# Attention start-up and order of steps: separate waits for q and norms, key and query loads on two queues, sums before the second split, eight spare products

## Chip, cores and metric

One core of a Trainium2 chip runs the whole kernel. The metric is device time in microseconds (us), the median of the runs; lower is better. Engines: PE is TensorE, PEld its weight loads, DVE is VectorE, ACT is ScalarE, POOL is GpSimd, SP is SyncE, which here issues most transfers.

## What is computed

The input x has 8 batches of 512 tokens of width 256. Per batch: layer norm, token attention, a residual, channel attention, a residual, then a mixture of eight experts over all tokens. The part around the change is the token attention:

```python
qk = (x @ Wqk).reshape(b, n, H, dh).transpose(0, 2, 1, 3)     # 16 heads of 16
dot = jnp.einsum('bhnd,bhmd->bhnm', qk, qk)
q2 = jnp.sum(qk * qk, axis=-1)
logits = (2.0 * dot - q2[..., :, None] - q2[..., None, :]) / math.sqrt(dh) * tau
attn = jax.nn.softmax(logits, axis=-1)
```

Keys and queries are the same matrix q, and the logits also need the sums of squares q2 (the norms).

## The kernel before

Scores are computed as one product over 102 rows: q is split into three bf16 parts (so that bf16 products keep nearly full precision), the norms likewise. Six pairings of q's parts fill 96 rows of the operands OPA (keys) and OPB (queries), and norms beside ones fill six more. The rows get there by way of memory: `store` (L361) writes the three parts of one half of q (8 heads) to `q_parts`, `store_norms` (L368) writes `norm_parts`, and `load` (L372) brings them back in the order that the operands need. There are four groups of four heads; `load_keys` (L317) issues four transfers for a group and `load_queries` (L325) seven, all counted on `op_loaded[g]`, on which TensorE waits before a group's first score product. All stores count on one semaphore, `q_written`: a batch's loads wait for all seven of its stores.

Each engine runs its own program, in order, over the same hand-written timetable. A lap has 16 positions; in the lap of batch b each engine does the two score units of the position (`att`: scores on TensorE, exponentials on ScalarE), then the steps that POST_AT (batch b - 1, after its attention), LATE_AT (batch b - 2: end of the block, router), EARLY_AT (batch b + 2: first statistics) and PRE_AT (batch b + 1: what attention needs) list there, in this order, then `att_end` (products with the values). Two laps without scores come first, for batches 0 and 1.

The steps of PRE_AT, of which most engines have a share: `xt0`, `xt1` transpose the normalized input; `qk0`, `qk1` project the halves of q (TensorE L991), copy them (ScalarE L518, L519) and square them (GpSimd L428); `split0`, `split1` split a half into parts (VectorE L690 to L694); `sq` sums the squares on TensorE (L1000) into the PSUM bank PA, and VectorE copies the sums to NF (L701) and splits them into NP (L703 to L709); SP's `sq` does the stores and the loads of groups 0 and 1. `v0` and `v1` project the values (TensorE L1010, ScalarE's copy L529). Groups 2 and 3 are loaded by SP at position 0 of the next lap.

At position 6 the timetable lists `split1`, then `sq`:

```python
PRE_AT = {0: ['xt0'], 1: ['xt1'], 2: ['qk0'], 3: ['qk1'], 4: ['split0'], 6: ['split1', 'sq'], 14: ['v0'], 15: ['v1']}
```

PA is shared with the late steps. `z3t0` at position 7 (TensorE L1121) transposes the router's input into it, and before that waits in `others_emptied` (L332) until the next batch's sums have left PA:

```python
                pe.wait_ge(pre_free, PRE_USES * (b + BEHIND) + 5)
```

The fifth signal of a batch is that of the copy to NF. This wait stands in the laps of batches 2 to 6.

For batch 0 alone, the queries of group 0 are issued on ScalarE's queue: its step `sq` (L534) waits for all stores and then for a memset by GpSimd, and issues seven transfers; only after them does ScalarE come to `v0`. TensorE's program begins with a wait for the constants (`v_loaded`); its first work is `xt0` of batch 0.

Of the kernel before, what the change touches and what calls it, by code (L numbers as in the profile page):

```python
# [16 lines left out]
P = 128  # L17
C = N // P
KC = D // P
# [21 lines left out]
BEHIND = 3  # L41
BANK = POST_USES // 2
LOADS = 16 * 11
STORES = 16 * (3 * KC + 1)


CONST = {}
# [17 lines left out]


EARLY_AT = {8: ['norm1'], 9: ['z1']}
PRE_AT = {0: ['xt0'], 1: ['xt1'], 2: ['qk0'], 3: ['qk1'], 4: ['split0'], 6: ['split1', 'sq'], 14: ['v0'], 15: ['v1']}
# [89 lines left out]
def program(nc, x, weights, vecs, consts, experts1, experts2, out):  # L158
# [11 lines left out]
    with outer:  # L170
# [115 lines left out]
        q_written = sem("q_written")  # L286
        op_loaded = [sem(f"op_loaded{g}") for g in range(GROUPS)]
        s_full, e_ready, pv_done, po_read = sem("s_full"), sem("e_ready"), sem("pv_done"), sem("po_read")
        on_ready, otn_ready, z2_ready, x2t_ready = sem("on_ready"), sem("otn_ready"), sem("z2_ready"), sem("x2t_ready")
# [24 lines left out]
            first = g % 2 * 4  # L314
            return tile[:, g // 2, :].rearrange("p (h n) -> p h n", h=H // KC)[:, first:first + 4]

        def load_keys(eng, g):  # L317

            a, first = operand(OPA, g), g % 2 * 4
            v = qs[g // 2].rearrange("k d h n -> (k d) h n")[:, first:first + 4]  # L320
            for at, parts in ((0, 3), (3, 2), (5, 1)):
                eng.dma_start(a[DH * at:DH * (at + parts)], v[0:DH * parts]).then_inc(op_loaded[g], 16)
            eng.dma_start(a[6 * DH:6 * DH + 3], ns[:, 4 * g:4 * g + 4, :]).then_inc(op_loaded[g], 16)

        def load_queries(eng, g):  # L325

            o, first = operand(OPB, g), g % 2 * 4
            for at, part in ((5, 2), (4, 1), (3, 1), (2, 0), (1, 0), (0, 0)):
                eng.dma_start(o[DH * at:DH * at + DH], qs[g // 2][part][:, first:first + 4]).then_inc(op_loaded[g], 16)
            eng.dma_start(o[6 * DH + 3:6 * DH + 6], ns[:, 4 * g:4 * g + 4, :]).then_inc(op_loaded[g], 16)  # L330

        def others_emptied(pe, b):  # L332
# [16 lines left out]
        def sync_program(sp):  # L349
            xv = x.rearrange("(b p c) e -> b p c e", p=P, c=C)  # L350
            sp.dma_start(X[:, 0:C, :], xv[0]).then_inc(x_loaded, 16)
            sp.dma_start(VV[:, :], vecs).then_inc(v_loaded, 16)
            sp.dma_start(KT[:, :], consts).then_inc(v_loaded, 16)
            wview = weights.rearrange("p (w k n) -> p w k n", w=6, k=KC)
            sp.dma_start(WA[:, :, :, :], wview[:, 0:2]).then_inc(w_loaded, 16)
            sp.dma_start(WB[:, :, :, :], wview[:, 2:6]).then_inc(w_rest, 16)
            for b in range(1, B):
                sp.dma_start(X[:, C * b:C * b + C, :], xv[b]).then_inc(x_rest, 16)
            sp.wait_ge(setup_pool, 6)

            def store(b, m):  # L361
                wait_alone(sp, qp_ready, KC * b + m + 1, alone)
                for g in (2 * m, 2 * m + 1):
                    at_least(sp, op_loaded[g], LOADS * b)
                for k in range(3):
                    sp.dma_start(qs[m][k].rearrange("d h n -> h d n"), QP[:, m, k, :]).then_inc(q_written, 16)

            def store_norms(b):  # L368
                at_least(sp, np_ready, b + 1)
                sp.dma_start(ns.rearrange("x h n -> h x n"), NP[:, :, :]).then_inc(q_written, 16)  # L370

            def load(b, m):  # L372

                wait_alone(sp, q_written, STORES * (b + 1), alone)
                at_least(sp, s_full, UNITS * b - UNITS // 2 * (1 - m))
                for g in (2 * m, 2 * m + 1):
                    load_keys(sp, g)
                    if not (isinstance(b, int) and b == 0 and g == 0):
                        load_queries(sp, g)

            def clear(b):

                sp.dma_start(rows.rearrange("(e b p r) f -> b p e (r f)", e=NE, b=B, p=P)[ds(b, 1)]
                             .rearrange("a p e f -> (a p) e f"),
                             ZERO[:, :].unsqueeze(1).to_broadcast([P, NE, C * ROW])).then_inc(rows_clear, 16)

            def att(b, par, pos, first):
                if pos == 0:
                    load(b, 1)
                if pos == 9:  # L390
                    clear(b)

            do = {"att": att}

            def sq(b, par):
                store(b, 0)
                store(b, 1)
                store_norms(b)
                load(b, 0)
            do["sq"] = sq  # L400
            return do
# [83 lines left out]
        def scalar_program(act):  # L485
# [25 lines left out]
            def qk(m):  # L511
                def step(b, par):

                    take(b, 2 + m)
                    at_least(act, sq_ready, KC * b)
                    at_least(act, qp_ready, KC * b)
                    at_least(act, q_written, STORES * b)
# [21 lines left out]
            do["sq"] = sq  # L539

            def ontok(b, par):
                for m in range(KC):
# [72 lines left out]
        def vector_program(dve):  # L615
# [289 lines left out]
        def tensor_program(pe):  # L905
            t = nc.tensor
            ident = const("ident")
            pe.wait_ge(v_loaded, 32)

            def give(b, j):  # L910

# [224 lines left out]
            def prefix(b, par):  # L1136
# [7 lines left out]

        tables = (RI, WI, OK, DUMP, FE)
        mix.close()
        begun = dict(begun_ready=begun_ready, pre_full=pre_full, pre_free=pre_free, q_written=q_written, s_full=s_full,
                     rows_clear=rows_clear, pv_done=pv_done, po_read=po_read, late_free=late_free)
        apart = ExitStack()
        with apart:  # L1150
# [209 lines left out]
def stage2(nc, made, tables, tables_ready, const, rows, ys, experts1, experts2, begun):  # L1360
# [65 lines left out]
    def sync(sp):  # L1426
        sp.wait_ge(begun["begun_ready"], 1)
        sp.wait_ge(begun["pre_full"], PRE_USES * B)
        sp.wait_ge(begun["q_written"], STORES * B)
        for t in range(NUNITS):  # L1430
            if t == BEGUN:
                sp.wait_ge(tables_ready, 1)
            row = nc.sync.value_load(WI[0:1, t:t + 1], min_val=0, max_val=(NE - 1) * P)
            if t >= 1:
                sp.wait_ge(b1_ready, t)
                sp.wait_ge(w1_lo, PIECES * t)
            sp.dma_start(WG1[:, :], experts1[bass.ds(row, P), :]).then_inc(w1_loaded, 16)
            if t == 0:
                sp.wait_ge(begun["s_full"], UNITS * B)
                sp.wait_ge(begun["rows_clear"], 16 * B)  # L1440
            if t >= 1:
                sp.wait_ge(b2_ready, t)
                sp.wait_ge(w2_lo, PIECES * t)
            sp.dma_start(WG2[:, :], experts2[bass.ds(row, P), :]).then_inc(w2_loaded, 16)

    def gpsimd(pool, do):
# [3 lines left out]
        def gather_rows(t):  # L1450
            if t == 0:
                pool.wait_ge(begun["begun_ready"], 1)
                pool.wait_ge(begun["pre_full"], PRE_USES * B)
                pool.wait_ge(begun["q_written"], STORES * B)
            if t == 1:
                pool.wait_ge(begun["rows_clear"], 16 * B)
            if t == BEGUN:
# [58 lines left out]
    def scalar(act, do):  # L1516
# [36 lines left out]
            a.copy(region(0, j), PH[:, u % BANKS, :]).then_inc(h_hi, 1)  # L1553

        def unit0(*_):
            act.wait_ge(begun["q_written"], STORES * B)
# [374 lines left out]
```

## Time and profile before

| | us |
|---|---|
| median of 3 runs (1199.58 to 1200.95) | 1200.26 |
| profiled execution, its time | 1197.19 |
| profiled execution, its span | 1195.4 |
| PE busy | 1051.1 (88%) |
| ACT busy | 719.6 (60%) |
| DVE busy | 636.1 (53%) |
| POOL busy | 388.1 (32%) |

The page also gives the granted TensorE clock (0.961 in the mean of the span; 1.0 is the 2.4 GHz level, 0.5 the 1.2 GHz level) and the share of the 16 DMA engines' time in use. Busy shares are means over stages: scores begin some 37 us after the start and the experts' products follow from about 560 us, so what a single wait is worth is read in its own stage, in the timelines and tables of waits. In a timeline a row is a run of like instructions: start, length from the first start to the last end, engine, line of the program, operation, output and inputs, count; in brackets the idle time ahead of it on its engine and what ended it.

### The profile page before, as it was taken

What the parts mean: (1) busy time and instruction counts of PE and PEld (TensorE: products, weight loads), DVE (VectorE), ACT (ScalarE), POOL (GpSimd) and SP (SyncE); (2) the same over time, 40 slices, a digit from 0 to 9 for tenths busy, and PEclk for the clock granted to TensorE, in tenths of its full rate; (3) what the DMA queues carried; (4) which work ended last, traced back from release to release, by engine and by line L of the source; (5) the groups of instructions that cost most, each with busy time, mean ns of one, the idle gap of its engine ahead of it and who ended that gap; (6) DMA issues with size and microseconds to landing.
All of it is one profiled execution on the core that took longest, in us unless ns stands there. A gap on an engine that the chain in (4) does not pass through costs nothing. (4 is left out here: it accounts for less than half of the span.)

```text
span 1195.4 us, 18206 instructions
## 1 busy us (share of the span) xinstructions
PE 1051.1 (88%) x6204; PEld 732.8 (61%) x6204; DVE 636.1 (53%) x1844; ACT 719.6 (60%) x1106; POOL 388.1 (32%) x353
## 2 busy tenths in 40 slices
PE   3899989998999899997698775999999999988976
PEld 1334545544454454553488665888888888978962
DVE  5225273453635544344684468555565655658727
ACT  1697766665666666675454543566565665667715
POOL 5011022302323040222354215434434344343315
PEclk9899999999999999998899888999999999989889
DMA  7682706253161632732332222443344433446546
GB/s 262 125 238 62 235 29 225 78 181 124 45 234 51 212 91 79 247 133 89 132 112 89 76 76 67 161 141 124 129 126 141 145 125 124 138 155 196 172 170 269
DMA packets 48973, 167.68 MB, mean 140 GB/s; under 512 B 10160, under 2 KB 16688, under 8 KB 42864
## 3 DMA queue, kind: packets, MB, share of 16 engines
q1 hardware_dynamic: 38122, 136.94, 34.3%
q0 software_dynamic: 10560, 29.14, 7.9%
q8 instruction: 53, 0.87, 0.3%
q10 hardware_dynamic: 198, 0.41, 0.2%
q14 instruction: 40, 0.33, 0.1%
HBM read 102.74 MB, written 63.70 MB: 139 GB/s over the span
## 5 line engine op out<-in xcount | busy, mean ns | idle before, releaser
L583 ACT ACTIVATE E<-PS,VV 128x1024 f32<-128x1024 f32 x256 | 271.5, 1119 | 62.2 <-PE PS L960 56.8
L1698 PE MATMUL PH<-XP,W1P 128*128 128x512 f32 (+1 forms) x1104 | 238.0, 374 | 25.1 <-DVE XP L1622 16.3
L1726 PE MATMUL PY<-W2P,HP 128*128 128x256 f32 x1872 | 242.9, 287 | 11.9 <-issue 9.2
L1726 PEld LDWEIGHTS PY<-W2P,HP 128*128 128x128 f32 x1872 | 230.2, 192 | 15.7 <-issue 12.9
L1698 PEld LDWEIGHTS PH<-XP,W1P 128*128 128x128 f32 x1104 | 190.4, 197 | 63.4 <-DVE XP L1622 18.4
L1639 DVE TENSOR_TENSOR HP<-PH,HP 128x512 fp32r<-128x512 f32 x156 | 107.3, 691 | 108.6 <-ACT HP L1553 96.9
L1548 ACT ACTIVATE PH<-PH,B 128x512 f32<-128x512 f32 (+1 forms) x184 | 107.5, 596 | 70.4 <-PE PH L1698 56.7
L960 PE MATMUL PS<-OPB,OPA 102*128 102x512 bf16 x512 | 138.8, 389 | 8.6 <-ACT E L583 5.1
L943 PE MATMUL PO<-E,VA 128*32 128x512 f32 x1024 | 146.3, 622 | 0.0
L1471 POOL DMA_INDIRECT choice_rows<-Y,DI x78 | 78.3, 1004 | 179.1 <-DVE Y L1596 162.1
L960 PEld LDWEIGHTS PS<-OPB,OPA 102*128 102x128 bf16 x512 | 38.0, 98 | 154.8 <-ACT E L583 65.8
L1539 ACT CAST W2P<-WG 128x512 fp32r<-128x512 f32 x92 | 56.4, 620 | 125.8 <-PE PY L1726 114.2
L452 POOL DMA_INDIRECT expert_rows<-PAY,SLOT x64 | 63.3, 990 | 173.7 <-issue 88.3
L1633 DVE TENSOR_TENSOR W2P<-WG,W2P 128x512 fp32r<-128x512 f32 x92 | 70.8, 779 | 79.5 <-ACT W2P L1539 67.6
L1553 ACT CAST HP<-PH 128x512 fp32r<-128x512 f32 x156 | 91.6, 587 | 4.9
L1464 POOL DMA_INDIRECT XG<-expert_rows,RI x78 | 81.1, 1040 | 32.1 <-issue 23.0
L1482 POOL TENSOR_TENSOR BW<-WG,G 128x1024 f32<-128x1024 f32 (+1 forms) x23 | 45.5, 1978 | 90.9 <-DVE DI L1618 90.8
L1628 DVE TENSOR_TENSOR W1P<-WG,W1P 128x512 fp32r<-128x512 f32 x92 | 60.1, 691 | 11.5 <-ACT W1P L1532 9.3
L1046 PE MATMUL PB<-WB,OTN 128*128 128x256 f32 x256 | 58.8, 383 | 0.2 <-issue 0.2
L803 DVE TENSOR_TENSOR X<-PB,X 128x512 f32<-128x512 f32 x16 | 11.0, 689 | 85.1 <-PE PB L1046 85.1
L1046 PEld LDWEIGHTS PB<-WB,OTN 128*128 128x128 f32 x256 | 47.4, 190 | 11.6 <-issue 5.8
L1532 ACT CAST W1P<-WG 128x512 fp32r<-128x512 f32 x92 | 52.7, 624 | 0.0
(240 smaller groups left out, 1265.7 us busy)
## 6 DMA issues: line engine op xcount, KB each, us to landing
expert_rows<-ZERO SPq DMA_DIRECT2D x8, 4160.0 KB, 12.5
WG<-experts SPq DMA_DIRECT2D x23, 1152.0 KB
WG<-experts SPq DMA_DIRECT2D x23, 1028.0 KB
OPB<-q_parts SPq DMA_DIRECT2D x186, 64.0 KB
YC<-choice_rows SPq DMA_DIRECT2D x8, 1024.0 KB, 13.4
q_parts<-QP SPq DMA_DIRECT2D x48, 128.0 KB
OPA<-q_parts SPq DMA_DIRECT2D x32, 192.0 KB
X<-x SPq DMA_DIRECT2D x8, 512.0 KB, 11.2
```

The costliest lines, as they stand in the source:

```text
L583: a.activation(E[:, s % 2, h, :, :], PS[:, u % 2, :, :], ACT.Exp, scale=vec("tau_t")[:, 4 * (s // 2) + h:4 * (s // 2) + h + 1]).then_inc(e ...
L943: i = t.matmul(PO[32 * h:32 * h + 32, :], VA[:, par, 2 * jp + jc, 4 * g + h, :], E[:, s % 2, h, jc, :], start=(jp == 0 and jc == 0), stop= ...
L960: ins = t.matmul(PS[:, u % 2, jc, :], OPA[0:KA, m, key:key + P], OPB[0:KA, m, hh * N:hh * N + N], start=True, stop=True)
L1046: ins = t.matmul(ps[:, c * D:c * D + D], lhs[:, k, cc * P:cc * P + P], rhs(k), start=(k == 0), stop=(k == KC - 1))
L1464: g.indirect_dma_start(out=XG[:, t % 2, i, :], out_offset=None, in_=rows, in_offset=IND(ap=RI[:, b // HALVES, b % HALVES:b % HALVES + 1], ...
L1471: g.indirect_dma_start(out=ys, out_offset=IND(ap=DI[:, t % 2, i:i + 1], axis=0), in_=Y[:, t % 2, i, :], in_offset=None).then_inc(y_sent[t ...
L1548: last = a.activation(r, r, ACT.Gelu_apprx_tanh, bias=B1[:, n * j + k:n * j + k + 1])
L1553: a.copy(region(0, j), PH[:, u % BANKS, :]).then_inc(h_hi, 1)
L1633: v.tensor_tensor(piece(W2P[:, 1, :], q), piece(WG2, q), piece(W2P[:, 0, :], q).bitcast(f32), ALU.subtract).then_inc(w2_lo, 1)
L1639: v.tensor_tensor(region(1, j), PH[:, u % BANKS, :], region(0, j).bitcast(f32), ALU.subtract).then_inc(h_lo, 1)
L1698: last = m.matmul(PH[:, u % BANKS, at:at + w], W1P[:, a, k * HID + c * P:k * HID + c * P + P], XP[:, o, k, 0:w], start=(k == 0 and (a, o) ...
L1726: last = m.matmul(PY[:, i, :], HP[:, a, at:at + P], W2P[:, o, c * D:(c + 1) * D], start=(c == 0 and (a, o) == terms[0] and i % 2 == 0), st ...
```

## The change

- The semaphore `q_written` is replaced by three: `q_stored[0]` and `q_stored[1]` for the halves of q, and `n_stored` for the norms. Loads of q wait for their half alone, and the transfer of norms, last in each load, waits for `n_stored`. `store_norms` waits until the loads of the batch before are done, and VectorE does not overwrite NP before the norms of the batch before are stored.
- At position 6, `sq` stands ahead of `split1`. VectorE follows this order in every lap. In SP's step the norms' store stands between the two halves' stores.
- Batch 0, group 0: the queries are issued by SP, between the norms' store and the store of the second half; the keys by ScalarE's queue, after the copy of v1.
- TensorE begins with eight products of the 128 x 128 identity with itself, into the bank PO, which the first value product overwrites.

```diff
-STORES = 16 * (3 * KC + 1)
+PARTS = 16 * 3
+SPARE = 8
-PRE_AT = {... 4: ['split0'], 6: ['split1', 'sq'], 14: ['v0'], 15: ['v1']}
+PRE_AT = {... 4: ['split0'], 6: ['sq', 'split1'], 14: ['v0'], 15: ['v1']}
-        def load_keys(eng, g):
+        def load_keys(eng, b, g):
...
                 eng.dma_start(a[DH * at:DH * (at + parts)], v[0:DH * parts]).then_inc(op_loaded[g], 16)
+            eng.wait_ge(n_stored, 16 * (b + 1))
             eng.dma_start(a[6 * DH:6 * DH + 3], ns[:, 4 * g:4 * g + 4, :]).then_inc(op_loaded[g], 16)
...
             def store_norms(b):
-                at_least(sp, np_ready, b + 1)
-                sp.dma_start(ns.rearrange("x h n -> h x n"), NP[:, :, :]).then_inc(q_written, 16)
+                wait_alone(sp, np_ready, b + 1, alone)
+                for g in range(GROUPS):
+                    at_least(sp, op_loaded[g], LOADS * b)
+                sp.dma_start(ns.rearrange("x h n -> h x n"), NP[:, :, :]).then_inc(n_stored, 16)
             def load(b, m):
-                wait_alone(sp, q_written, STORES * (b + 1), alone)
+                wait_alone(sp, q_stored[m], PARTS * (b + 1), alone)
                 at_least(sp, s_full, UNITS * b - UNITS // 2 * (1 - m))
                 for g in (2 * m, 2 * m + 1):
-                    load_keys(sp, g)
                     if not (isinstance(b, int) and b == 0 and g == 0):
-                        load_queries(sp, g)
+                        load_keys(sp, b, g)
+                        load_queries(sp, b, g)
...
             def sq(b, par):
                 store(b, 0)
+                store_norms(b)
+                if isinstance(b, int) and b == 0:
+                    sp.wait_ge(q_stored[0], PARTS)
+                    load_queries(sp, b, 0)
                 store(b, 1)
-                store_norms(b)
                 load(b, 0)
...
                     a.copy(VA[:, par, 2 * i:2 * i + 2, :, 0:DH],
                            PA[:, :].rearrange("p (c h d) -> p c h d", c=2, h=H)).then_inc(pre_free, 1)
+                    if isinstance(b, int) and b == 0 and i == 1:
+                        act.wait_ge(q_stored[0], PARTS)
+                        load_keys(act, b, 0)
-            def sq(b, par):
-                if isinstance(b, int) and b == 0:
-                    act.wait_ge(q_written, STORES)
-                    act.wait_ge(setup_pool, 6)
-                    load_queries(act, 0)
...
                 dve.wait_ge(pre_free, PRE_USES * b + 5)
+                at_least(dve, n_stored, 16 * b)
                 pre.did(v.tensor_copy(NP[:, 0, :], NF[:, 0, :]))
...
             pe.wait_ge(v_loaded, 32)
+            for _ in range(SPARE):
+                t.matmul(PO[:, 0:P], ident, ident, start=True, stop=True)
```

The other waits on `q_written` (ScalarE before it overwrites q's parts, and SP, GpSimd and ScalarE at the start of the experts' stage, L1429 and later) become waits on the three semaphores with the same meaning.

## Rows read from the trace of the kernel before

**Rows 1.** Window: us; PE, PEld, DVE, ACT, POOL busy (count); clock, DMA share, GB/s.

```profile
100.00:300.00 200.00, 183.95 (x1033) 96.76 (x1032) 93.35 (x339) 131.09 (x165) 42.45 (x42) 0.98 0.42 135
```

**Rows 2.** Waits of TensorE, 174 to 535 us: us in total, times, longest.

```profile
PE PA L1121 <- DVE NF L701: 10.5, 4, 2.6
...
PE PA L1121 <- issue: 2.6, 1, 2.6
```

**Rows 3.** Timeline of TensorE, lap of batch 2: start us, us, what [idle before].

```profile
169.98 0.59 PE L1000 MATMUL PA<-SQ,KT 128*16 128x512 f32 x1
...
171.37 1.04 PE L960 MATMUL PS<-OPB,OPA 102*128 102x512 bf16 x4
174.99 0.65 PE L1121 MATMUL PA<-KT,PAY 128*128 128x128 f32 x4 [2.58 <-DVE NF L701]
...
177.44 1.04 PE L1063 MATMUL PB<-KT,ON 128*128 128x128 f32 x8
```

**Rows 4.** Timeline of VectorE, the same stretch.

```profile
171.11 1.37 DVE L756 TENSOR_SCALAR ON<-X,MV,SM 128x256 f32<-128x256 f32 x4
...
174.18 0.67 DVE L701 COPY NF<-PA 16x512 f32<-16x512 f32 x1
...
186.26 0.19 DVE L838 TENSOR_REDUCE R<-PA 128x4 f32<-128x32 f32 x1 [6.88 <-PE PA L1131]
```

**Rows 5.** Timeline of ScalarE, the same stretch.

```profile
172.01 2.12 ACT L583 ACTIVATE E<-PS,VV 128x1024 f32<-128x1024 f32 x2 [1.48 <-PE PS L960]
```

**Rows 6.** Timeline of TensorE, the same step in the lap of batch 5.

```profile
391.70 0.81 PE L1121 MATMUL PA<-KT,PAY 128*128 128x128 f32 x4 [2.65 <-DVE NF L701]
...
395.74 1.04 PE L1063 MATMUL PB<-KT,ON 128*128 128x128 f32 x8
```

**Rows 7.** Window behind that wait (columns as in the first group).

```profile
391.70:394.80 3.10, 3.10 (x14) 0.84 (x15) 3.00 (x7) 0.59 (x1) 0.00 (x0) 0.56 0.40 128
```

**Rows 8.** Timeline of all engines, the start of the kernel.

```profile
1.67 0.43 SPq L353 DMA_DIRECT2D KT<-consts  x1
...
10.02 1.09 PE L980 MATMUL PA<-KT,Z 128*128 128x128 f32 x4 [10.02 <-DVE Z L676]
...
13.50 3.52 POOL L420 MEMSET VA<- 128x4096 f32 x1
...
19.08 1.17 POOL L428 TENSOR_TENSOR SQ<-QF 128x512 f32<-128x512 f32 x1 [0.73 <-ACT QF L518]
...
19.55 1.89 PE L1000 MATMUL PA<-SQ,KT 128*16 128x512 f32 x4 [1.16 <-ACT QP L519]
...
20.90 3.94 SPq L366 DMA_DIRECT2D q_parts<-QP  x6
...
22.51 0.67 DVE L701 COPY NF<-PA 16x512 f32<-16x512 f32 x1
...
23.23 1.99 PE L1010 MATMUL PA<-WA,XT 128*128 128x256 f32 x8 [1.80 <-DVE NF L701]
...
25.53 0.34 SPq L370 DMA_DIRECT2D norm_parts<-NP  x1
...
27.84 2.76 ACTq L329 DMA_DIRECT2D OPB<-q_parts  x6
27.90 1.26 SPq L322 DMA_DIRECT2D OPA<-q_parts  x3
...
31.28 0.59 ACT L529 COPY VA<-PA 128x512 f32<-128x512 f32 x1 [11.78 <-issue]
...
31.92 3.78 PE L1010 MATMUL PA<-WA,XT 128*128 128x256 f32 x8 [6.69 <-ACT VA L529]
...
36.88 1.89 PE L960 MATMUL PS<-OPB,OPA 102*128 102x512 bf16 x4 [1.19 <-DMA OPB<-norm_parts]
```

**Rows 9.** DMA issues: KB each, median us from issue to landing.

```profile
KT<-consts SPq DMA_DIRECT2D x1, 609.0 KB, 5.8
```

**Rows 10.** Window of the first loads of operands; last two columns DMA share, GB/s.

```profile
28.00:37.00 9.00, 3.90 (x9) 2.64 (x10) 1.46 (x5) 1.17 (x2) 1.35 (x1) 0.62 0.95 183
```

More of the change, by code:

```diff
@@ L67 @@
 EARLY_AT = {8: ['norm1'], 9: ['z1']}
-PRE_AT = {0: ['xt0'], 1: ['xt1'], 2: ['qk0'], 3: ['qk1'], 4: ['split0'], 6: ['split1', 'sq'], 14: ['v0'], 15: ['v1']}
+PRE_AT = {0: ['xt0'], 1: ['xt1'], 2: ['qk0'], 3: ['qk1'], 4: ['split0'], 6: ['sq', 'split1'], 14: ['v0'], 15: ['v1']}
 POST_AT = {2: ['residual', 'untok0'], 3: ['untok1'], 4: ['ontok'], 5: ['proj'], 6: ['z2'], 8: ['x2t'], 9: ['qkc'], 10: ['gram'],
@@ L285, in program @@
         post_free = [sem("post_free0"), sem("post_free1")]
-        q_written = sem("q_written")
+        q_stored, n_stored = [sem("q_stored0"), sem("q_stored1")], sem("n_stored")
         op_loaded = [sem(f"op_loaded{g}") for g in range(GROUPS)]
@@ L322, in load_keys, with load_queries @@
                 eng.dma_start(a[DH * at:DH * (at + parts)], v[0:DH * parts]).then_inc(op_loaded[g], 16)
+            eng.wait_ge(n_stored, 16 * (b + 1))
             eng.dma_start(a[6 * DH:6 * DH + 3], ns[:, 4 * g:4 * g + 4, :]).then_inc(op_loaded[g], 16)
-        def load_queries(eng, g):
+        def load_queries(eng, b, g):
             o, first = operand(OPB, g), g % 2 * 4
@@ L329, in load_queries @@
                 eng.dma_start(o[DH * at:DH * at + DH], qs[g // 2][part][:, first:first + 4]).then_inc(op_loaded[g], 16)
+            eng.wait_ge(n_stored, 16 * (b + 1))
             eng.dma_start(o[6 * DH + 3:6 * DH + 6], ns[:, 4 * g:4 * g + 4, :]).then_inc(op_loaded[g], 16)
@@ L365, in store @@
                 for k in range(3):
-                    sp.dma_start(qs[m][k].rearrange("d h n -> h d n"), QP[:, m, k, :]).then_inc(q_written, 16)
+                    sp.dma_start(qs[m][k].rearrange("d h n -> h d n"), QP[:, m, k, :]).then_inc(q_stored[m], 16)
             def store_norms(b):
-                at_least(sp, np_ready, b + 1)
-                sp.dma_start(ns.rearrange("x h n -> h x n"), NP[:, :, :]).then_inc(q_written, 16)
+                wait_alone(sp, np_ready, b + 1, alone)
+                for g in range(GROUPS):
+                    at_least(sp, op_loaded[g], LOADS * b)
+                sp.dma_start(ns.rearrange("x h n -> h x n"), NP[:, :, :]).then_inc(n_stored, 16)
             def load(b, m):
-                wait_alone(sp, q_written, STORES * (b + 1), alone)
+                wait_alone(sp, q_stored[m], PARTS * (b + 1), alone)
                 at_least(sp, s_full, UNITS * b - UNITS // 2 * (1 - m))
                 for g in (2 * m, 2 * m + 1):
-                    load_keys(sp, g)
                     if not (isinstance(b, int) and b == 0 and g == 0):
-                        load_queries(sp, g)
+                        load_keys(sp, b, g)
+                        load_queries(sp, b, g)
             def clear(b):
@@ L516, in step @@
                     at_least(act, qp_ready, KC * b)
-                    at_least(act, q_written, STORES * b)
+                    at_least(act, q_stored[m], PARTS * b)
                     a.copy(QF[:, m, :], bank(b, 2 + m)).then_inc(qf_ready, 1)
@@ L530, in step @@
                            PA[:, :].rearrange("p (c h d) -> p c h d", c=2, h=H)).then_inc(pre_free, 1)
+                    if isinstance(b, int) and b == 0 and i == 1:
+                        act.wait_ge(q_stored[0], PARTS)
+                        load_keys(act, b, 0)
                 return step
             do["v0"], do["v1"] = vv(0), vv(1)
-            def sq(b, par):
-                if isinstance(b, int) and b == 0:
-                    act.wait_ge(q_written, STORES)
-                    act.wait_ge(setup_pool, 6)
-                    load_queries(act, 0)
-            do["sq"] = sq
             def ontok(b, par):
@@ L1146, in program @@
         mix.close()
-        begun = dict(begun_ready=begun_ready, pre_full=pre_full, pre_free=pre_free, q_written=q_written, s_full=s_full,
+        begun = dict(begun_ready=begun_ready, pre_full=pre_full, pre_free=pre_free, q_stored=q_stored, n_stored=n_stored, s_full=s_full,
                      rows_clear=rows_clear, pv_done=pv_done, po_read=po_read, late_free=late_free)
@@ L1428, in sync @@
         sp.wait_ge(begun["pre_full"], PRE_USES * B)
-        sp.wait_ge(begun["q_written"], STORES * B)
+        for m in range(KC):
+            sp.wait_ge(begun["q_stored"][m], PARTS * B)
+        sp.wait_ge(begun["n_stored"], 16 * B)
         for t in range(NUNITS):
@@ L1453, in gather_rows @@
                 pool.wait_ge(begun["pre_full"], PRE_USES * B)
-                pool.wait_ge(begun["q_written"], STORES * B)
+                for m in range(KC):
+                    pool.wait_ge(begun["q_stored"][m], PARTS * B)
+                pool.wait_ge(begun["n_stored"], 16 * B)
             if t == 1:
@@ L1555, in unit0 @@
         def unit0(*_):
-            act.wait_ge(begun["q_written"], STORES * B)
+            for m in range(KC):
+                act.wait_ge(begun["q_stored"][m], PARTS * B)
+            act.wait_ge(begun["n_stored"], 16 * B)
             bias(0)
```

## Prediction, made before the changed kernel was run

> **What bounds the kernel now.** I read the page first, then windows, waits and timelines of the stages that the edit touches. In the attention stage TensorE is busy 183.95 of 200 us and ScalarE, second, 131.09 [rows 1], so TensorE sets the pace and each of its idle stretches is time of the kernel. The table of its waits names one that the change touches: 10.5 us in four waits on NF, VectorE's copy of the sums of squares, and a fifth wait of 2.6 us before the same line put down to "issue" [rows 2]. Five such waits is what the code asks for: the transposes `z3t0` of the laps of batches 2 to 6 wait until NF has emptied the PSUM bank PA. One lap shows why NF is late. The sums leave TensorE at 169.98 + 0.59 = 170.57, the last score product at 172.41, and TensorE then stands until 174.99 [rows 3]. VectorE ends `z2` at 172.48, but copies NF only at 174.18 [rows 4]: in between it splits the second half of q, which stands ahead of the sums in its order. The scores' exponentials keep ScalarE busy to 174.13 [rows 5].
>
> Such a wait has a second price. From the transposes to the next step, L1063, TensorE took 177.44 - 174.99 = 2.45 us in the lap of batch 2 [rows 3] and 395.74 - 391.70 = 4.04 us in that of batch 5 [rows 6], where the granted clock averaged 0.56 [rows 7]: it had fallen to the 1.2 GHz level in the wait, and rose to 2.4 GHz again after some 3 us of work. Three of the five waits ended so (batches 3, 5 and 6), at about 1.59 us each.
>
> At the start, TensorE's first score product runs at 36.88, released by the last load of OPB [rows 8]. Behind that stands a line: norms stored at 25.53, all stores landed at 27.84, then ScalarE's queue issues the queries and SP's the keys. ScalarE sits in that issue until 31.28, so the copy of v0 and with it TensorE's v1 come late, and v1 runs at the low level (3.78 us against 1.99 for the same eight products [rows 8]).
>
> **The change, part by part.**
>
> *Sums ahead of the second split, in every batch.* VectorE executes the same nine instructions in another order. NF can start when `z2` ends, 172.48 in place of 174.18 [rows 4], since the sums were there at 170.57 [rows 3]. So each wait shrinks by 1.70, to about 0.9 us: 5 x 1.70 = **8.5 us**. Nothing is given back behind it: z3t0 needs neither a new exponential nor `z2`; the split, the norms' split and the statistics behind them end when they end now; and VectorE is then idle 6.88 us before its next input [rows 4]. The store of the second half moves behind the norms, but its loads belong to the next lap.
>
> *The clock after these waits.* A wait of 0.9 us leaves TensorE busy on both sides. No wait that short precedes a fall in the rows I read, so I take the three falls as gone: 3 x 1.59 = **4.7 us**. Bounds: one of them saved, 1.6; if runs without this profile have all five, 8.0.
> The Trainium skill ("TensorE: Matmul & The Clock Gate", section "HAM oscillation — how this bites in real kernels") describes a kernel whose every wait between bursts of products puts the array back to half rate. Here only three of five did; by that rule the term would be 8.0 and the sum 3.3 us larger.
>
> *The eight spare products.* KT lands about 1.67 + 5.8 = 7.5 [rows 8, 9]. Four 128 x 128 products took 1.09 at 10.02 (the low level: the same form takes 0.65 at 174.99 [rows 3, 8]), so eight take 2.2 and end at 9.7, inside TensorE's first idle 10.02 us. Were KT 2 us later, they would cost up to 2 us. What they can give is an earlier rise of the clock. GpSimd's squares stand behind its memset of VA, which ends at 17.02 whatever TensorE does; two squares of about 1.1 then end at 19.3 rather than 20.25 [rows 8]. So 0 to 1.0; I take 0.8, as the work that preceded the rise begins 2.5 us earlier.
>
> *The first operands.* The sums leave TensorE at 21.44, and NF waited until 22.51 for the split [rows 8]: 1.0 us is gained. The norms' chain takes 25.53 - 22.51 = 3.0, so the norms go out at 24.5, and at 23.7 with the spare products' 0.8. The first three stores are issued from 20.90 at 3.94 / 6 = 0.66 each; a store lands 2.3 after its issue begins (25.53 to 27.84 [rows 8]), so q's first half is in memory at 20.90 + 1.3 + 2.3 - 0.8 = 23.7, as the norms go out. SP then issues the queries from about 24.1 to 26.9 (six in 2.76 [rows 8]) and their norms to 27.2; the second half's store follows (its split now ends after the norms', at about 25.6) and then group 1's loads. ScalarE no longer issues ahead of v0: v0's products begin after NF's copy, at 21.4, and take 1.99, its copy 0.59; v1, with so short a gap, takes 1.99 too; its copy ends at about 26.7, and the keys are issued to about 28.5 (1.26 on SP, somewhat more on ScalarE's queue, and their norms).
> When do they land? Over 28 to 37 the DMA share was 0.95 at 183 GB/s [rows 10], 1647 kB; groups 0 and 1 are 4 x 406 = 1624 kB (96 rows of 4 x 512 two-byte values, and three of norms). So loads of this shape ran at 183 GB/s, and the first product waited for nearly all of it. Now 406 kB of queries, 393 of store and 406 of keys are on the way before it: 1205 kB / 183 GB/s = 6.6 us, beginning about 1.2 after the first issue: 24.1 + 1.2 + 6.6 = 31.9; I take **32.2** in place of 36.88, a gain of 4.7. Bounds: 31.0 (the last issue and the norm store's 2.3) and 36.5 (group 1's 812 kB share the way: 2017 kB, 11 us).
> Against it goes the clock. TensorE will idle from 26 to 32, as it now did from 25.2 to 31.9, after which v1 ran at the low level. Before, v1 and the first scores preceded the rise; now scores alone must: 2 to 3 us more of them at the low level, at about 0.45 us each (1.59 for some 3 us, above): 1.0, between 0 and 1.5. Net **3.7 us**.
>
> *Waits on split semaphores elsewhere* (ScalarE, SP and GpSimd at L1429 and later, VectorE's wait on n_stored) ask for stores a lap old: nothing.
>
> **Sum:** 8.5 + 4.7 + 3.7 = 16.9. The profiled execution took 1197.19, so 1180.3 in its terms; it lies 3.07 below the median of the runs, 1200.26, and against that I forecast **1183.4 us**.
>
> **Rivals.**
> *The loads are bound by transfer, not by order.* The engines' share of 0.95 with both queues in use [rows 10] speaks for it; that the first product waited for the keys' and queries' neighbours too is the same point. Then all 2017 kB come before the first product, T = 36.5, and the start gains 0.4 - 1.0 = -0.6: 8.5 + 4.7 - 0.6 = 12.6, 1187.7 us. The Trainium skill ("DMA: Bandwidth & Descriptors", section "Issuing engines are not separate DMA queues") says that queues of several engines end on the same 16 DMA engines and that using several saves only the issue.
> *Another wait takes NF's place.* If TensorE had to stand until the exponentials end at 174.13 [rows 5], each wait would lose only 174.99 - 174.13 = 0.86, and the clock falls would stay: 4.3 + 3.7 = 8.0, 1192.3 us. Against it: the order of TensorE puts two steps ahead of the next scores that need no new exponential.
> *Slower.* VectorE now stands at the sums with the split and the statistics behind it. If the sums were late, all of that would be. Place: VectorE at step 6 of each lap. It decides from sums later than z2's end plus VectorE's slack, 172.48 + 6.88 = 179.4, nearly 9 us later than in the row; to pass the 16.9 won, five laps would need 3.4 us beyond that, and each further us costs 5: with 4 us, 1203. Only a clock much lower than shown would do it.
> *No change.* The saving is given back where attention hands over to the experts, if a load there, not TensorE, sets the moment: 1200. I saw no such wait end last.
>
> **How the numbers follow.** Forecast 0.70; bound by transfer 0.13; other wait 0.08; no change 0.05; slower 0.04. A measurement here tells about 0.2% (2.4 us) from no change. Faster: 0.70 + 0.13 + 0.08 = 0.91; same 0.05; slower 0.04. The low end: 8.5 + 8.0 + 5.9 - 0.4 = 22, 1178, and a little for the spread of runs: 1177. The high end: 8.5 + 1.6 - 1.1 (start at 36.5, clock 1.5) = 9.0, 1191. That takes in the transfer rival and leaves out the rest.
>
> **What would show it.** In the changed profile NF comes before the split's L690 in each lap, the wait on NF ahead of L1121 is about 0.9 us, five times, and transposes to L1063 take 2.45 everywhere; the keys leave on ScalarE's queue near 27 to 28.5, v1 takes 1.99 and the first score product stands near 32. If that product is still after 36, or if the five waits stay above 1.5 us under another name, I am wrong in that term; if the total falls by less than 9, in both.

## The result

The changed kernel took 1176.53 us in the median of 9 runs (1172.26 to 1179.09), the kernel before 1198.73 in 10 (1194.11 to 1205.46). The ratio is 0.9808, with an interval of 0.9785 to 0.983: some 23 us faster, clear of noise. The median lies 0.5 us outside the range of the prediction, on its fast side; the interval (1173 to 1178 us) reaches into it. The profiled execution took 1177.43 us, with a span of 1175.6.

First the waits of TensorE in the laps (the table of waits from 150 to 540 us of the changed kernel: us in total, times, longest):

```profile
PE PB L1104 <- DVE AT L800: 9.4, 5, 1.9
...
PE PA L1128 <- DVE NF L705: 3.3, 4, 0.9
...
PE PA L1128 <- issue: 0.8, 1, 0.8
```

The five waits on NF, 10.5 and 2.6 us before [rows 2], are now 3.3 and 0.8: 9.0 us less. The wait on AT, of 2 us in each lap, is what remains. The table also has one wait of 6.6 us before L1104, at 537.38; the kernel before has the same wait of 6.58 us at 559.19, so the change leaves it as it was.

The laps in the timeline of TensorE, first the kernel before (rows that were not shown yet), then the changed kernel. L1121 before and L1128 after are the transposes behind the wait, L1063 and L1070 the next step; the row at 285.75, and at 274.13 after, is the first score product of the loop's second pass.

```profile
245.41 1.11 PE L1121 MATMUL PA<-KT,PAY 128*128 128x128 f32 x4 [2.65 <-DVE NF L701]
...
249.36 1.04 PE L1063 MATMUL PB<-KT,ON 128*128 128x128 f32 x8
...
285.75 1.43 PE L960 MATMUL PS<-OPB,OPA 102*128 102x512 bf16 x4 [2.28 <-issue]
286.97 4.95 PE L1046 MATMUL PB<-WE,OTN 128*128 128x256 f32 x16
...
321.33 0.65 PE L1121 MATMUL PA<-KT,PAY 128*128 128x128 f32 x4 [2.58 <-DVE NF L701]
...
463.57 0.94 PE L1121 MATMUL PA<-KT,PAY 128*128 128x128 f32 x4 [2.62 <-issue]
...
575.79 1.08 PE L1709 MATMUL PT<-KT,XG 128*128 128x128 f32 x4 [9.10 <-DMA XG<-expert_rows,RI]
```

```profile
167.58 0.65 PE L1128 MATMUL PA<-KT,PAY 128*128 128x128 f32 x4 [0.80 <-DVE NF L705]
...
170.03 1.04 PE L1070 MATMUL PB<-KT,ON 128*128 128x128 f32 x8
...
237.82 0.65 PE L1128 MATMUL PA<-KT,PAY 128*128 128x128 f32 x4 [0.86 <-DVE NF L705]
...
240.27 1.04 PE L1070 MATMUL PB<-KT,ON 128*128 128x128 f32 x8
...
274.13 1.04 PE L967 MATMUL PS<-OPB,OPA 102*128 102x512 bf16 x4
275.00 3.62 PE L1053 MATMUL PB<-WE,OTN 128*128 128x256 f32 x16
...
306.24 0.65 PE L1128 MATMUL PA<-KT,PAY 128*128 128x128 f32 x4 [0.79 <-DVE NF L705]
...
443.18 0.63 PE L1128 MATMUL PA<-KT,PAY 128*128 128x128 f32 x4 [0.83 <-issue]
...
445.61 1.04 PE L1070 MATMUL PB<-KT,ON 128*128 128x128 f32 x8
...
555.04 1.08 PE L1722 MATMUL PT<-KT,XG 128*128 128x128 f32 x4 [8.86 <-DMA XG<-expert_rows,RI]
```

In the changed kernel the next step follows 2.45, 2.45 and 2.43 us behind the transposes; before it was 3.95 in the lap shown. Second, from the transposes at 245.41 to those at 321.33 before are 75.92 us, from 237.82 to 306.24 after 68.42. Of these 7.5 us, 1.8 are the wait and 1.5 the low clock behind it. The rest, 4.2, is at 285.75: TensorE had waited 2.28 us for nothing that the profile shows, and its next step L1046 took 4.95 us, against 3.62 for the same sixteen products (L1053) after; from 285.75 to 289.75 the granted clock averaged 0.57. No such wait stands at 274.13. The prediction knew nothing of this row.

The start, in the timeline of all engines of the changed kernel:

```profile
7.35 3.78 PE L915 MATMUL PO<-KT 128*128 128x128 f32 x16 [7.35 <-DMA KT<-consts]
...
10.92 0.73 PE L987 MATMUL PA<-KT,Z 128*128 128x128 f32 x4
...
13.26 1.98 PE L998 MATMUL PB<-XT,WA 128*128 128x512 f32 x4 [1.17 <-ACT XT L509]
...
16.93 2.48 POOL L436 TENSOR_TENSOR SQ<-QF 128x512 f32<-128x512 f32 x2
...
20.54 0.68 DVE L705 COPY NF<-PA 16x512 f32<-16x512 f32 x1
...
23.63 0.34 SPq L375 DMA_DIRECT2D norm_parts<-NP  x1
...
23.94 1.99 PE L1017 MATMUL PA<-WA,XT 128*128 128x256 f32 x8 [0.68 <-ACT VA L537]
...
25.08 2.68 SPq L331 DMA_DIRECT2D OPB<-q_parts  x6
...
25.98 1.29 ACTq L323 DMA_DIRECT2D OPA<-q_parts  x3
...
31.29 1.89 PE L967 MATMUL PS<-OPB,OPA 102*128 102x512 bf16 x4 [5.36 <-DMA OPB<-norm_parts]
...
36.27 0.60 PE L967 MATMUL PS<-OPB,OPA 102*128 102x512 bf16 x2 [0.29 <-ACT E L587]
```

The spare products run from 7.35 to about 10.9 and not to 9.7: a spare product is two products in the program (16 for eight), and takes some 0.44 us. They hold back the first transposes to 10.92, yet q's products at 13.26 take 1.98 for four, where the kernel before took 3.78 at 12.83. The squares start at 16.93, when the memset of VA ends, as reckoned. Then everything comes as the prediction had it, within a microsecond: norms out at 23.63 (23.7 was reckoned), v1 in 1.99, queries at 25.08 (24.1), keys on ScalarE's queue at 25.98 (26.7). The first score product runs at 31.29, 5.6 us earlier than at 36.88 [rows 8], and the third position's scores begin at 36.27, 4.98 later; in the kernel before they begin at 41.86, also 4.98 after the first.

The lead over the kernel before is thus 5.6 us at the first score, 15.1 at 306.24 (321.33), 20.4 at 443.18 (463.57), 20.7 at the first transposes of the experts (555.04 and 575.79) and 19.8 at the end of the span. All of it is won before the experts.

### The profile page after: what moved, and what is told of

Its sections match the earlier page's. It is cut to its first block and busy times, and to the rows that moved or that the text cites. A ratio compares the mean times of both kernels' runs of the same rounds, so it can differ in the third digit from the quotient of the medians.

```text
span 1175.6 us, 18274 instructions
## 1 busy us (share of the span) xinstructions
PE 1050.9 (89%) x6220; PEld 735.6 (63%) x6220; DVE 635.7 (54%) x1844; ACT 718.9 (61%) x1106; POOL 385.6 (33%) x353
## 5 line engine op out<-in xcount | busy, mean ns | idle before, releaser
L1739 PE MATMUL PY<-W2P,HP 128*128 128x256 f32 x1872 | 245.4, 288 | 11.7 <-issue 8.9
L1053 PE MATMUL PB<-WB,OTN 128*128 128x256 f32 x256 | 58.9, 383 | 0.2 <-issue 0.2
L1053 PEld LDWEIGHTS PB<-WB,OTN 128*128 128x128 f32 x256 | 47.4, 190 | 11.7 <-issue 5.9
```

What stands on the lines that cost most here:

```text
L1053: ins = t.matmul(ps[:, c * D:c * D + D], lhs[:, k, cc * P:cc * P + P], rhs(k), start=(k == 0), stop=(k == KC - 1))
L1739: last = m.matmul(PY[:, i, :], HP[:, a, at:at + P], W2P[:, o, c * D:(c + 1) * D], start=(c == 0 and (a, o) == terms[0] and i % 2 == 0), st ...
```

## Experiments

Two questions: does the gain split as the prediction had it (waits, clock falls, start), and what was the wait at 285.75? The runs were made on several chips, so gains are compared by the ratios and not by the medians. The table gives each run's median, its ratio to the kernel before on the same chip with its 95% interval, the first score product (T), the packets on the queue of instructions (q8), and TensorE's wait at the branch back of the loop over laps.

| kernel | median us | ratio | T | q8 | wait at branch back |
|---|---|---|---|---|---|
| before | 1198.73 | 1 | 36.88 | 53 | 2.28 |
| changed | 1176.53 | 0.9808 (0.9785 to 0.983) | 31.29 | 44 | none |
| e1 order alone | 1190.41 | 0.9914 (0.9883 to 0.9944) | 39.63 | 53 | 1.4 and 0.6 |
| e2 old order, rest of the change | 1195.53 | 0.9961 (0.9937 to 0.9985) | 38.43 | 44 | none |
| e3 before, waits filled | 1194.64 | 0.998 (0.9959 to 1.0) | 36.71 | 53 | 2.20 |
| e4 changed, no spare products | 1183.12 | 0.9869 (0.9846 to 0.9893) | 32.46 | 53 | 2.38 and 0.3 |
| e5 before, spare products alone | 1196.76 | 0.998 (0.9962 to 0.9998) | 36.89 | 44 | none |
| e6 changed, four spare | 1183.07 | 0.987 (0.9848 to 0.9892) | 32.02 | 53 | 2.71 and 2.69 |
| e7 changed, keys on SP | 1175.85 | 0.9797 (0.9774 to 0.982) | 32.02 | 44 | none |
| e8 changed, NF ahead of z2 | 1175.59 | 0.9802 (0.9781 to 0.9822) | 31.78 | 44 | none |
| e9 changed, spare behind v1 | 1176.12 | 0.9802 (0.9773 to 0.9832) | 32.84 | 44 | none |
| e10 changed, spare behind the loop | 1181.60 | 0.9836 (0.9811 to 0.9861) | 32.76 | 53 | 2.41 |
| e11 e8 and a shorter memset | 1172.23 | 0.9769 (0.9745 to 0.9793) | 31.38 | 44 | none |
| e12 before, order and spare | 1185.00 | 0.9862 (0.9837 to 0.9887) | 38.62 | 44 | none |

### The parts of the change

**e1**, the order alone:

```diff
-PRE_AT = {... 6: ['split1', 'sq'], ...}
+PRE_AT = {... 6: ['sq', 'split1'], ...}
```

> The kernel before with the sums ahead of the second split, and nothing else. If the gain in the laps is the shorter waits and the clock falls that they caused, each of the five waits before L1121 falls from 2.6 to about 0.85 us (9.0 in all) and none is followed by a low clock (4.7 to 8.0, for three to five falls). The start loses, since all loads still wait for all stores and the last store now comes after the second split: about 2.8 us later, first score product near 39.5. Sum: 11 to 14 us faster than before, 1185 to 1188. If the falls are worth nothing outside the one profile: 6 us faster. If the laps' gain were only given on to another wait: 3 us slower.

It took 1190.41, a gain of 10 us by the ratio; 11 to 14 were expected. Waits of 0.80 to 0.86 and T = 39.63 came as written. No clock fall followed the five waits, but two came at other places of the laps (at the waits on AT at 271.88 and 344.40), and the wait at the branch back stayed. The profile is of the slowest of the seven executions, 1194.23, so it may show more falls than the others had.

**e2**, the changed kernel with the old order (the same line, turned round in the changed kernel).

> The changed kernel with the second split ahead of the sums again, as before. The five waits are back at 2.6 us with their clock falls. The norms go out 1 us later than in the changed kernel, so the first score product comes near 32.3 in place of 36.88 before. If the start is worth what its first product shows: 4 to 5 us faster than before, about 1194. If the start carries what the prediction missed (some 6 us more than its profile shows): 10 us faster, 1188.

The miss here is T: 38.43 and not 32.3. Its timeline of the start:

```profile
22.95 2.94 PE L1017 MATMUL PA<-WA,XT 128*128 128x256 f32 x8 [2.36 <-DVE NF L705]
...
26.56 3.78 PE L1017 MATMUL PA<-WA,XT 128*128 128x256 f32 x8 [0.68 <-ACT VA L537]
...
30.39 1.61 ACTq L323 DMA_DIRECT2D OPA<-q_parts  x3
...
32.04 0.56 ACTq L325 DMA_DIRECT2D OPA<-norm_parts  x1
...
38.43 1.89 PE L967 MATMUL PS<-OPB,OPA 102*128 102x512 bf16 x4 [8.09 <-DMA OPA<-norm_parts]
```

The norms' copy to NF is 1.7 us later, TensorE waits for it 2.36 us, and v0 and v1 behind that run at a falling and then the low clock, 2.94 and 3.78 us. Since ScalarE issues the keys behind v1's copy, they go out at 30.39 instead of 25.98, in the same moments as group 1's loads on SP's queue, and land last. So the separate waits are worth nothing without the order: the two parts of the start hang together. In its profile all five waits were followed by a low clock (3.83 to 4.06 us to the next step). The time is 4.7 us below the kernel before by the ratio, as was expected (4 to 5), but that is luck: T is 1.55 later than before, not 4 to 5 earlier, and what its profile gains is the wait at the branch back, which is gone (the lap with it takes 71.88 us, from 248.35 to 320.23, against 75.92).

**e3**, the waits filled. TensorE's idle time before the transposes is spent on nine products into a bank that the next step overwrites:

```diff
+                    if k == 0 and not (isinstance(b, int) and b + BEHIND >= B):
+                        pe.wait_ge(post_free[0], BANK * (b + 1) + 5)
+                        for _ in range(9):
+                            t.matmul(PB[:, 0, 0:P], ident, ident, start=True, stop=True)
                     ps = give_late(b, k)
```

> The kernel before with nine spare products of the identity (about 2.2 us at the high clock) in TensorE's wait before L1121, in the five laps that have it; they go to a bank that the next step overwrites. The wait on NF stays, only TensorE is busy in it, so what is won is the price of the clock falls alone. If falls follow these waits in most runs: 5 to 8 us faster, 1191 to 1194, and the profile shows no low clock after the five waits. If they are worth little: no change.

The ratio gives 2.4 us, between 0 and 4.9, where 5 to 8 were expected. The waits shrank to 0.57 to 0.64 of idle time, and none was followed by a low clock; but the clock now fell elsewhere. Two windows of e3 (us; busy time of PE, PEld, DVE, ACT and POOL with counts; granted clock; DMA share; GB/s), behind a filled wait and behind the wait on AT of that lap:

```profile
245.00:249.00 4.00, 3.81 (x28) 2.26 (x28) 3.71 (x11) 2.17 (x3) 0.00 (x0) 1.00 0.38 115
272.50:276.50 4.00, 4.00 (x11) 3.20 (x12) 0.00 (x0) 0.58 (x1) 3.08 (x4) 0.57 0.32 108
```

At 245 the clock is full, at 272.5 it averages 0.57. In the kernel before, that lap's wait on AT was passed at full clock and the wait on NF was not. The same holds in two more laps: the waits on AT at 418.87 and 490.69 are now followed by a clock of 0.69 and 0.65 (418 to 422, 490 to 494). So a fall that is taken away at one wait can come back at another. Taking three away won 2.4 us and not three times 1.59, though the interval just reaches that.

**e12**, the kernel before with the order and the spare products.

> The kernel before with the sums ahead of the second split and the eight spare products; loads wait for all stores, as before. Waits of 0.85 us, 44 packets, no wait at the branch back, first score product near 39. The order alone gave 1190; without the wait at the branch back and its clock fall 4 us less: 1186. What is then left to the changed kernel's 1176 to 1177 is the start, 39 against 31.3: 8 us in the traces. If the parts do not add up this way (1181 or 1190), the account lacks something.

1185.00 against 1186 expected, with T = 38.62. By the ratios the gains are 10.3 us for the order alone (e1), 16.6 with the spare products, 23.0 with the separate waits as well, on a time of 1199. The last step, 6.4 us, is what the separate waits and the new order of issue at the start add, 7.3 in T (38.62 to 31.29).

**e7**, the first keys on SP's queue behind the queries, nothing on ScalarE's:

```diff
                     load_queries(sp, b, 0)
+                    load_keys(sp, b, 0)
...
-                    if isinstance(b, int) and b == 0 and i == 1:
-                        act.wait_ge(q_stored[0], PARTS)
-                        load_keys(act, b, 0)
```

> The changed kernel with the first keys issued by SP behind the first queries, and nothing on ScalarE's queue. The keys' four transfers take 1.6 us of SP's issue; they can start at 28.1, two us later than on ScalarE's queue (25.98), and the second half's store and group 1 come 1.6 us later. If the two queues are worth the issue time: first score product near 32.5 to 33, 1 to 2 us slower than the changed kernel. If the transfers are bound by the 16 engines alone: the keys no longer share the way with the second store, product at 31.3 or earlier, no change.

T = 32.02 and 1175.85 us: no difference that can be measured. The second queue is not what makes the start faster. This is what the Trainium skill ("DMA: Bandwidth & Descriptors", section "Issuing engines are not separate DMA queues") says, that several issuing engines save the issue time only; the trace agrees, with 0.7 us in T.

### The wait at the branch back

**e4**, `SPARE = 0` in the changed kernel.

> The changed kernel without the eight spare products. If they are worth the 0.8 us that I put down, the first score product moves from 31.3 to about 32.1 and the time rises by 0.5 to 1.5. If they cost more than they give (in the profile they end at 10.9 and hold back the first transposes by 0.9 us), the time falls by up to 1. If they decide the start: 3 us or more slower.

1183.12, that is 6.6 us slower than the changed kernel (7.3 by the ratios): the size of the last of the three cases, but not for its reason, as T is only 1.2 us later. Most of the rest is in the lap of the branch back, 72.90 us (239.01 to 311.91) against 68.42 in the changed kernel; the wait is there again:

```profile
277.77 1.03 PE L967 MATMUL PS<-OPB,OPA 102*128 102x512 bf16 x4 [2.38 <-issue]
```

What the kernels with such a wait have in common is seen in the table of DMA queues (packets, MB, share of 16 engines): before, then changed.

```profile
q8 instruction: 53, 0.87, 0.3%
```

```profile
q8 instruction: 44, 0.72, 0.3%
```

Nine packets of instructions, 0.15 MB, are fetched in the kernel before and not in the changed one. The same view for 290 to 410 us, a stretch inside the loop's second pass, tells where they are missing: before, then changed, which has no row of q8 there.

```profile
q8 instruction: 6, 0.10, 0.4%
q14 instruction: 3, 0.02, 0.1%
```

```profile
q14 instruction: 3, 0.02, 0.1%
```

It is so in all fourteen kernels: those with 53 packets have 5 or 6 on q8 in this stretch, those with 44 have none; from 150 to 270, in the first pass, all have 5 or 6. The view does not name the engine that q8 serves. That it is TensorE is concluded from TensorE's wait at the branch back, which is there with the one and not with the other.

The eight spare products stand at the head of TensorE's program and move everything behind them, the loop over laps too, by 32 instructions. Hence the theory for the next four runs: with the loop in its new position its code is still at hand at the branch back, and TensorE goes on at once.

**e5**, the kernel before with the eight spare products.

> The kernel before with the eight spare products alone. Theory now: besides the clock at the start, they move the rest of TensorE's program on by 32 instructions (a weight load and a product each, 16 times), so that at the end of the loop over laps the branch back finds its target still loaded. The queue of instructions then carries 44 packets in place of 53, and the 2.3 us in which TensorE waits for nothing shown at the first scores of the second pass, with the clock fall behind it, are gone: 4 us, and up to 1 at the start, so 1193 to 1195. Rival, the products act through the clock at the start alone: 53 packets, the wait stays, 0 to 1 us, 1198.

The wait is gone and the packets are 44, as the theory of the position has it. But the time, 1196.76, is above the 1193 to 1195 expected: it fell by 2.4 us only (0.2 to 4.6), which leaves both the 4 us and the rival's 0 to 1 possible. In its profile each of the five waits is followed by a low clock, but that profile is the slowest of the twelve executions, 1204.27, so whether this is what the others gave back stays open. The window behind one of the waits (columns as above):

```profile
248.60:252.00 3.40, 3.40 (x15) 1.17 (x16) 3.30 (x8) 0.59 (x1) 0.00 (x0) 0.57 0.42 127
```

**e6**, `SPARE = 4`.

> The changed kernel with four spare products. They end at about 9.1 and hold back nothing, so the first score product should come no later than 31.3, or up to 0.9 earlier. By the clock theory the time is that of the changed kernel, 1176 or a little less. By the theory of the program's position it depends on whether 16 instructions are enough: with 44 packets 1176, with 53 packets and the 2.3 us wait 1180 to 1181.

Sixteen instructions are not enough: 53 packets, two waits, and 1183.07, as without spare products.

```profile
277.60 1.11 PE L967 MATMUL PS<-OPB,OPA 102*128 102x512 bf16 x4 [2.71 <-issue]
281.40 2.90 PE L1053 MATMUL PB<-WE,OTN 128*128 128x256 f32 x6 [2.69 <-issue]
```

**e9**, the eight products behind v1, where TensorE waits for its first operands:

```diff
-SPARE = 8
+SPARE = 0
...
                     ins.then_inc(pre_full, 1)
+                    if isinstance(b, int) and b == 0 and i == 1:
+                        for _ in range(8):
+                            t.matmul(PO[:, 0:P], ident, ident, start=True, stop=True)
```

> The changed kernel with its eight spare products moved from the start to behind v1, where TensorE waits over 5 us for the first operands: the program behind them is as long as in the changed kernel, but the clock at the start is that of the kernel without them (first score product near 32.5). Theory of the program's position: 44 packets, no wait at the branch back, about 1 us slower than the changed kernel, 1177 to 1178. Theory of the clock at the start: 53 packets or not, as without spare products, 1183.

**e10**, the same eight behind the loop, in the lap of batch 6 (into PB ahead of `give_late` of batch 4).

> The changed kernel with its eight spare products moved behind the loop over laps (into the wait before the transposes of batch 4, where they take about 1 us): as many instructions as in the changed kernel, none of them ahead of the loop. Theory of the program's position: 53 packets, the wait of 2.3 to 2.7 us at the branch back stays, 1183, as without spare products. Rival, the number of instructions or any spare work decides: 44 packets, 1177.

These two decide. In e9 T is 32.84, later than without spare products (32.46), so the start has nothing from them; yet it has 44 packets, no wait at the branch back, and 1176.12, by the ratio the time of the changed kernel. (T is 1.5 later than there, so what the eight do at the start is less than these times can tell.) The queue of instructions in e9, and TensorE's first score product of the second pass with the transposes ahead of it and behind it:

```profile
q8 instruction: 44, 0.72, 0.3%
```

```profile
237.67 0.65 PE L1132 MATMUL PA<-KT,PAY 128*128 128x128 f32 x4 [0.87 <-DVE NF L706]
...
273.98 1.04 PE L968 MATMUL PS<-OPB,OPA 102*128 102x512 bf16 x4
...
306.09 0.65 PE L1132 MATMUL PA<-KT,PAY 128*128 128x128 f32 x4 [0.80 <-DVE NF L706]
```

In e10 there are as many instructions, but none ahead of the loop, and T is 32.76, as in e9; the same two views show 53 packets and the wait, and the time is 1181.60:

```profile
q8 instruction: 53, 0.87, 0.3%
```

```profile
237.59 0.65 PE L1133 MATMUL PA<-KT,PAY 128*128 128x128 f32 x4 [0.86 <-DVE NF L706]
...
276.38 1.03 PE L968 MATMUL PS<-OPB,OPA 102*128 102x512 bf16 x4 [2.41 <-issue]
...
310.17 0.65 PE L1133 MATMUL PA<-KT,PAY 128*128 128x128 f32 x4 [0.79 <-DVE NF L706]
```

Up to 237.6 the two run alike; then the lap with the branch back takes 68.42 us in e9 and 72.58 in e10, 4.2 more. By the ratios e10 is 4.1 slower; these intervals (0.9773 to 0.9832, 0.9811 to 0.9861) overlap a little, and the traces decide. So the spare products are worth their place in the program, not their work. Why 32 instructions are enough and 16 are not was not tried. The Trainium skill ("Runtime: NRT & Kernel Launch", section "Instruction fetch mechanics") says that an engine's instructions come in blocks of 16 KiB through a small memory of its own, and that a taken branch whose target is not in it waits for a fetch. The trace agrees: 0.15 MB in nine packets is 16 to 17 KB each, and the wait stands at the branch. What was at hand there is at least 0.10 MB in the changed kernel: 120 us of the first pass (150 to 270) took 6 packets, 120 us of the second (290 to 410) none.

### Going on

**e8**: NF is copied in a step of its own at position 5, which VectorE's order puts ahead of z2.

```diff
+            def sums(b, par):
+                take(b, 4)
+                v.tensor_copy(NF[:, 0, :], PA[0:H, :]).then_inc(pre_free, 1)
+            do["sums"] = sums
...
-PRE_AT = {... 6: ['sq', 'split1'], ...}
+PRE_AT = {... 5: ['sums'], 6: ['sq', 'split1'], ...}
```

> The changed kernel with NF copied ahead of z2 as well (a step of its own at position 5). NF then starts some 1.3 us earlier, and the five waits of 0.8 to 0.87 us before the transposes go: 4.2 us faster than the changed kernel, about 1172. If z2, now 0.7 us later, is what the next transposes wait for, part of it comes back there: 2 us. If the waits that are left go to the exponentials: no change.

The waits on NF are gone from the table (150 to 540 us; columns as in the first one), and most laps take 67.5 us in place of 68.4:

```profile
PE PB L1108 <- DVE AT L804: 9.4, 5, 1.9
PE PB L1108 <- issue: 6.6, 1, 6.6
```

But the time, 1175.59, can't be told from that of the changed kernel, where 4.2 less was expected. In the profile one lap is still long (69.22, from 302.23 to 371.45, with a low clock behind its wait on AT); where the rest of the gain went is not shown.

**e11** adds a shorter memset to e8: `g.memset(VA[:, :, :, :, DH:], 1.0)`, the half that the copies of v leave.

> The changed kernel with NF copied ahead of z2, and GpSimd's memset of VA cut to the half that the copies of v do not overwrite. The memset should take about 1.8 us in place of 3.5 and end near 15.3; squares and the first split then wait for q alone, 0.8 to 1.0 us earlier, and the first score product comes near 30.4. With the five waits gone: 1 us faster than with the sums' copy alone (1175.6), 2 faster than the changed kernel, 1174 to 1175. If the start is bound by the transfers: first product unchanged, 1175.6.

```profile
13.46 1.81 POOL L428 MEMSET VA<- 128x2048 f32 x1
...
15.97 1.04 POOL L436 TENSOR_TENSOR SQ<-QF 128x512 f32<-128x512 f32 x1 [0.70 <-ACT QF L526]
...
31.38 1.89 PE L971 MATMUL PS<-OPB,OPA 102*128 102x512 bf16 x4 [5.90 <-DMA OPA<-norm_parts]
```

The memset takes 1.81 and the squares start at 15.97, but T is 31.38, as in the changed kernel: the product waits for the keys' norms, and the second store and group 1's loads go out earlier too, which may be why (not tried). The time, 1172.23 (1170.22 to 1174.29 in five runs), is the lowest of all, 0.9769 of the kernel before; against the changed kernel the intervals still overlap a little.

## Why the prediction was wrong, step by step

- **Sums ahead of the split: right.** 8.5 us forecast, 9.0 in the trace; no other wait of the table grew by more than 0.4 us. (The rows have eight instructions of VectorE there, three of the split and five of the sums, and not nine.)
- **Clock falls behind the five waits, 4.7: too simple.** They are gone from these places, as forecast, but e3, which removes them alone, gains 2.4 us (0 to 4.9), and in its profile as many falls came at other waits. That every such wait has its fall is so in the profiles of e2 and e5 (five of five), but not in that of the kernel before (three of five). The changed kernel's own profile has one in the laps, at the wait on AT at 194.75. How many of the 23 us are falls can't be told from these runs.
- **The eight spare products, 0 to 1.0 and 0.8 taken: this step failed.** They were costed by what they do in the first 20 us, and what they do to the branch back was put at nothing. Measured by e4 they are worth 6.6 us (7.3 by the ratios), of which at most 1.2 is the start; most of the rest, 4.2 to 4.5 us in the traces, is the fetch of TensorE's code at the branch back (2.3 to 2.4 us of wait in most kernels, and in most profiles a low clock behind it), which e9 and e10 tie to their place ahead of the loop. The wait of 2.3 us "issue" ahead of the scores was in the table of waits from which rows 2 were taken, and the kernel's loop in its text; I didn't ask what ended that wait.
- **The first operands, 4.7 less 1.0: too small.** T came at 31.29 for 32.2, and the 1.0 for the low clock did not come: from the first to the third position's scores are 4.98 us in both kernels. 5.6 for 3.7. (The price that the 1.0 was worked out from, 1.59 for some 3 us, is about 0.5 a microsecond and not 0.45, which changes little.)
- **The rivals.** Bound by transfer (T = 36.5): no, and e7 shows that queues do not matter for it. Another wait in NF's place: no, 0.8 to 0.87 us were left as forecast. Slower and no change: no.

The sum of the trace: 5.6 (start) + 9.0 (waits) + 4.2 (branch back) + 4.6 (three falls) = 23.4; off it go 1.8 for a fall of the changed kernel's own (from 167.58 to 237.82 are 70.24 us, against 68.42 in the lap behind it) and some 2 that are lost between the last lap and the end of the span. That leaves 19.6, against the 19.8 between the two profiled executions.

## What to carry to other kernels

Here the copy that frees a shared PSUM bank was worth putting ahead of longer work in its engine's order (10.3 us in e1), and the table of waits by tile told which copy; the next such step, e8, emptied the waits and gained nothing that could be measured. Instructions added ahead of a loop can have a second cost or gain besides their time: they move the loop in the program, and what that did is read in the packets of the instruction queue and in a wait with no releaser at the branch back. When a part of a change is credited with a gain, move it to a place where it can do only one of the things it may do, as e9 and e10 did.

## What was not expected of the hardware

- Eight products that compute nothing, placed ahead of a loop, changed the packets of instructions on q8 from 53 to 44, since the loop's second pass was then run without any, and the time by 2.4 us (e5 against the kernel before), 6.2 (e12 against e1) and 7.3 (e4 against the changed kernel), by the ratios; four did not (e6: 53 packets, 1183.07).
- The TensorE clock falls behind a wait of 2.6 us in one lap and not in the next, and behind all five in e2 and e5; with these waits filled (e3), falls came at waits of 1.78 to 2.06 us that had been harmless. Executions of one kernel spread by up to 13 us (e1: 1181.54 to 1194.23); that the falls make this spread was not tried.
